# First images of both attentions: CLS keys cleared in the tokenizer, expert rows of two images fetched first, a new order of steps

## The chip, the cores and the metric

One Trainium2 chip, one core. The metric is the device time of one launch in microseconds (us), the median of several runs. Five engines work side by side, each with its own list of instructions: TensorE (PE; its weight loads are shown as PEld), VectorE (DVE), ScalarE (ACT), GpSimd (POOL) and SyncE (SP), which here only issues DMAs. They are ordered by semaphores alone: an instruction with `.then_inc(sem, n)` raises a semaphore when it is done, `wait_ge(sem, n)` holds an engine, and all that is behind it on that engine, until the semaphore stands at n.

## The reference

Sixteen images of 3 x 256 x 256 pass a small vision tower, in fp32:

```
h = tokenizer(x)                    # per image: three channels mixed by weights from edge and variance scores -> 256 rows of 256
h = concat([cls_tok, h])            # 257 tokens per image
h = h + attention0(layernorm(h))    # 16 query heads of 16, 4 key/value heads, rotary positions
h = h + experts(layernorm(h))       # 4 experts of width 1024, the best 2 per token, gated
h = h + attention1(layernorm(h))    # 16 heads, causal, position bias by head, projection biases
h = h + bit_ffn(layernorm(h))       # weights rounded to three levels, activations to 8 bits
```

## The kernel before, in words

The five parts are five stages, one after the other, each in a block of its own with its own on-chip tiles and semaphores (class `Scope`). `H` (the tokens, 128 partitions x 33 tiles x 256) and `ST` (sums for the layernorm) live through all of them. Tile 32 (`CLS`) of `H` holds the 16 CLS rows; images are two tiles of 128 rows each.

**Tokenizer** (`tokenizer`, line 94). All 16 images are kept in `X`. SyncE loads three planes per image (`load`, line 172), from the third image on in a hardware loop (`sp.Fori`), each image after the one two before it has landed. It then writes zeros to the experts' input rows in DRAM from the zeroed tile `ZERO` and waits for them. The engines work through the images with `image_loop`; VectorE's `mix` writes the tokens of image n into `H` one image later and raises `token`.

**Attention** (`attention`, line 593), called twice: "at0" with rotary positions, "at1" causal (`causal`). Each image passes four steps, and a loop `image_steps` (line 577) runs n from -3 to 16, in which every engine has its list of pieces for images n+3, n+2, n+1, n and n-1 (`rope_step` for at0, `causal_step` for at1). In the first three rounds most pieces are not alive, and `first(n)` adds the set-up. The chain that makes an image ready: ScalarE `normal` (normalized rows `XF`, fp16 high half `XNH`), GpSimd `normal_low` (`XNL`), TensorE `turn_normal`, ScalarE `normal_keep` (line 1046, `X16`), TensorE `project_queries` and `project_keys`, VectorE `rotate` and `rotate_keys`, ScalarE `queries_high` and `keys_high` (`RH`, `RKH`), GpSimd `queries_low` and `keys_low` (`RL`, `RKL`), and then SyncE's `query_stack` and `key_stack` (lines 839 and 854), which copy these halves into the operand stacks `QS` and `KS`, in 18 transfers per image in at0 and 12 in at1. TensorE's `cls_scores` and `scores` wait for the stacks.

Products are taken in halves: `WH` (`weights_high`, ScalarE) and `WL` (VectorE, line 1823) are the two fp16 parts of the weights `RAW`. `weights_high` waits for the semaphore `f_in`, which counts all of the first constants (`firsts_`), the weights among them.

The CLS rows of all images are treated at once. ScalarE writes their normalized halves, TensorE turns them (`cls_turn`), ScalarE keeps them (`cls_normal_keep`, line 1023, `XC`), TensorE makes `cls_products` from `XC`, `WH` and `WL`, VectorE takes these apart (`cls_columns`), SyncE stores the values to DRAM and waits for that store (`cls_values_out`, line 821) in its round n = -2, ahead of image 0's stacks. VectorE's `cls_stacks` fills blocks of `KBC`, `KBA` and `QBA`. `KBA` is 4 MB over all partitions and must be zero elsewhere: SyncE clears it by one transfer from a zeroed row `ZK` (line 819), the last thing before its rounds.

In at1 the experts' outputs are still to be added. GpSimd gathers them from DRAM by indirect DMAs: `cls_expert_rows`, `expert_rows(0)` at its start, `expert_rows(1)` in `first(-3)`, four per image, the others in its rounds, for image n+5 (line 880). The CLS rows share a buffer with image 1, so `expert_rows(1)` waits until VectorE has added them. VectorE's `experts_in` adds an image's rows and takes its statistics, ScalarE's `deviations` the root, VectorE's `row_scales` the scales. VectorE's `bias_rows` makes the position biases (`AUG`); SyncE puts four rows into them before it clears `KBA`, and `key_rows` copies them into the key stacks.

The functions that the diff touches:

## Time and profile before

| | us |
|---|---|
| median of 3 runs | 2002.91 (1999.51 to 2005.66) |
| the profiled execution | 2000.21 |
| its span | 1998.4 |
| PE busy | 1712.6 (86%) |
| DVE busy | 1206.2 (60%) |
| ACT busy | 1033.4 (52%) |
| POOL busy | 525.7 (26%) |

The profile shows one execution. Its times count from the start of the span. The page gives busy times of the engines; the windows split them by stretch: from:to, its length, then the busy us of PE, PEld, DVE, ACT and POOL (instructions in brackets), the TensorE clock that was granted (1.00 is 2.4 GHz, 0.50 is 1.2 GHz), the busy share of the 16 DMA engines and the GB/s that they moved. In a timeline a line holds one instruction or several like ones merged: start, busy time, engine (SPq is SyncE's queue), line of the kernel, operation, what it writes and reads, and in brackets how long the engine had been idle before and what ended that.

### The profile page before, as it was taken

The page shows a single profiled execution, that of the slowest core. Times are in us where ns is not written, and L with a number is a line of the kernel's source. Part 1 is how long each engine was busy: PE and PEld are TensorE (multiplying, and loading weights), DVE is VectorE, ACT ScalarE, POOL GpSimd, SP SyncE. Part 2 cuts the span into 40 slices and gives each one's busy share as a digit, 9 for nine tenths or more (in the row PEclk, how much of TensorE's full clock was granted, in tenths as well). Part 3 has the DMA queues.
Part 4 walks back from the last instruction along what each step waited for, and adds up shares of the span by engine and source line. Part 5 has one row for each costly group of instructions (what it writes and reads, how often), then busy time and mean ns, then how long its engine had stood idle before and what let it go on. Part 6 is the DMA issues. An engine that isn't in the chain of part 4 may idle for free. (4 is left out here: it accounts for less than half of the span.)

```text
span 1998.4 us, 48965 instructions
## 1 busy us (share of the span) xinstructions
PE 1712.6 (86%) x17746; PEld 1285.8 (64%) x17747; DVE 1206.2 (60%) x2524; ACT 1033.4 (52%) x1516; POOL 525.7 (26%) x549
## 2 busy tenths in 40 slices
PE   7999964999999754599999999998179999994697
PEld 6888843566666454488888888887146656652355
DVE  4888864778878556533333333331577777755897
ACT  5777752666665434333333333332146666643697
POOL 3333312222222058200000000000453344310586
PEclk9999986999999955699999999999589999997799
DMA  8910022111111046210110011100522222111011
GB/s 267 311 64 1 2 81 93 27 33 33 29 32 34 4 155 223 73 33 31 31 31 31 31 35 34 36 28 17 166 86 64 60 73 74 53 40 65 11 38 38
DMA packets 121130, 128.31 MB, mean 64 GB/s; under 512 B 16112, under 2 KB 108928, under 8 KB 120704
## 3 DMA queue, kind: packets, MB, share of 16 engines
q1 hardware_dynamic: 114688, 109.12, 17.2%
q0 software_dynamic: 6272, 16.85, 2.7%
q8 instruction: 116, 1.90, 0.4%
q14 instruction: 54, 0.44, 0.1%
HBM read 55.58 MB, written 39.39 MB: 48 GB/s over the span
## 5 line engine op out<-in xcount | busy, mean ns | idle before, releaser
L1737 DVE TENSOR_REDUCE at_MX<-at_BANKS 128x4 f32<-128x1024 f32 (+1 forms) x224 | 267.7, 1220 | 103.2 <-PE at_BANKS L1315 103.2
L2431 DVE SCALAR_TENSOR_TENSOR moe_HALF<-moe_P,moe_HALF 128x512 f32<-128x512 f32 x136 | 94.0, 692 | 385.5 <-PE moe_P L2238 385.5
L1091 ACT ACTIVATE at_PT<-at_BANKS 128x1024 f32<-128x1024 f32 (+1 forms) x256 | 227.1, 916 | 158.7 <-PE at_BANKS L1348 156.9
L2140 ACT ACTIVATE moe_HALF<-moe_P 128x512 f32<-128x512 f32 x136 | 81.2, 597 | 298.1 <-PE moe_P L2238 298.1
L2238 PE MATMUL moe_P<-moe_HALF,moe_W1H 128*128 128x256 f16 (+1 forms) x1152 | 190.0, 269 | 5.9 <-issue 4.2
L2251 PE MATMUL moe_PY<-moe_W2H,moe_HALF 128*128 x1088 | 190.8, 274 | 2.3 <-DVE moe_HALF L2435 2.3
L2238 PE MATMUL moe_P<-moe_HALF,moe_W3H 128*128 128x256 f16 (+1 forms) x1152 | 190.2, 267 | 0.0
L892 POOL DMA_INDIRECT at_YG<-moe_ys,SLOTI x2 | 1.7, 852 | 583.1 <-POOLq L66 582.8
L2238 PE MATMUL moe_P<-moe_HALF,moe_W1L 128*128 128x256 f16 (+1 forms) x576 | 153.3, 269 | 0.0
L2238 PE MATMUL moe_P<-moe_HALF,moe_W3L 128*128 128x256 f16 (+1 forms) x576 | 153.1, 267 | 0.0
L2251 PE MATMUL moe_PY<-moe_W2L,moe_HALF 128*128 x544 | 149.0, 274 | 0.0
L1370 PE MATMUL at_PO<-at_PT,at_V 128*32 128x256 f32 (+1 forms) x2048 | 123.4, 358 | 1.3 <-ACT at_PT L1091 1.2
L2238 PEld LDWEIGHTS moe_P<-moe_HALF,moe_W1H 128*128 x1152 | 107.6, 99 | 22.4 <-issue 10.4
L2238 PEld LDWEIGHTS moe_P<-moe_HALF,moe_W3H 128*128 x1152 | 109.3, 98 | 12.9
L2251 PEld LDWEIGHTS moe_PY<-moe_W2H,moe_HALF 128*128 128x128 f16 x1088 | 107.0, 98 | 15.6 <-issue 2.8
L2106 POOL DMA_INDIRECT moe_xs<-moe_HALF,moe_SLOTX x66 | 80.1, 1214 | 81.8 <-DVE moe_HALF L2299 62.0
L1315 PE MATMUL at_BANKS<-at_KS,at_QS 50*128 50x256 f16 (+1 forms) x1024 | 87.1, 263 | 11.4 <-DMA at_QS<-at_RL 5.4
L1348 PE MATMUL at_BANKS<-at_QS,at_KS 64*128 64x256 f16 (+1 forms) x1024 | 93.3, 260 | 3.3 <-DMA at_QS<-at_MT 2.0
L2146 ACT ACTIVATE moe_HALF<-moe_HALF 128x512 f16<-128x512 f32 x136 | 85.0, 625 | 20.5 <-DVE moe_HALF L2431 20.5
L1183 PE MATMUL at_BANKS<-at_X,at_WH 128*128 128x256 f16 (+1 forms) x512 | 93.6, 285 | 2.0 <-DVE at_R L1680 1.6
L2435 DVE TENSOR_TENSOR moe_HALF<-moe_HALF 128x512 f16<-128x512 f32 x136 | 93.1, 684 | 3.4
L1370 PEld LDWEIGHTS at_PO<-at_PT,at_V 128*32 128x32 f32 x2048 | 53.4, 109 | 52.8 <-issue 22.2
(416 smaller groups left out, 4234.9 us busy)
## 6 DMA issues: line engine op xcount, KB each, us to landing
moe_xs<-tok_ZERO SPq DMA_DIRECT2D x68, 256.0 KB, 2.6
tok_X<-in_x SPq DMA_DIRECT2D x48, 256.0 KB, 3.8
moe_RAW<-in_w SPq DMA_DIRECT2D x12, 1024.0 KB, 5.5
moe_ys<-moe_HALF SPq DMA_DIRECT2D x34, 256.0 KB, 2.2
at_KBA<-at_ZK SPq DMA_DIRECT2D x2, 4096.0 KB, 18.0
moe_XTF<-moe_xs SPq DMA_DIRECT2D x32, 256.0 KB, 2.7
at_QS<-at_RH SPq DMA_DIRECT2D x128, 32.0 KB
at_QS<-at_RH SPq DMA_DIRECT2D x64, 64.0 KB
```

Of the source, the lines that this page charges most:

```text
L1091: nc.scalar.activation(PT[:, p % 4, :, 0:w_], slots.at(f"T{p}")[:, :, 0:w_], ACT.Exp, scale=SCALE).then_inc(pt, 1)
L1183: mm = nc.tensor.matmul(out, a, b, start=(i == 0), stop=(i == n - 1), skip_group_check=True)
L1315: mm = nc.tensor.matmul(slot[:, i % 2, b0:b0 + width], QS[half(h, 50), m % 3, h // 2, c * P:(c + 1) * P], KS[half(h, 50), m % 3, kp(h // 2 ...
L1348: mm = nc.tensor.matmul(slot[:, i, c * KEY:c * KEY + KEY - q0], KS[half(h, 64), m % 3, kp(p), c * P:(c + 1) * P], QS[half(h, 64), m % 3, p ...
L1370: mm = nc.tensor.matmul(PO[u * VW:(u + 1) * VW, g, q0:KEY], V1[:, par, k, h if causal else g], PT[:, h // 2 % 4, u % 2, k * KEY:(k + 1) * ...
L1737: nc.vector.tensor_reduce(out, src, AX.X, ALU.max).then_inc(mx, 1)
L2140: nc.scalar.activation(SG[:, fp % 2], P13[:, fp % 2], ACT.Silu, scale=1.0 / WS).then_inc(sg, 1)
L2146: nc.scalar.activation(GH[:, par, 2 * fp:2 * fp + 2], GF[:, fp % 2].rearrange("p (f t) -> p f t", f=2), ACT.Copy).then_inc(gh, 1)
L2238: mm = nc.tensor.matmul(P13[:, b0 + fp % 2, i * BS + c * wide:i * BS + (c + 1) * wide], W[:, at], X[:, par, k, c * wide:(c + 1) * wide], s ...
L2251: mm = nc.tensor.matmul(PY[par][:, t * D:(t + 1) * D], G[:, par, f, t * P:(t + 1) * P], W[:, at], start=(n == 0), stop=(n == 3 * FC - 1), ...
L2431: nc.vector.scalar_tensor_tensor(out=GF[:, fp % 2], in0=P13[:, 2 + fp % 2], scalar=1.0 / WS, in1=SG[:, fp % 2], op0=ALU.mult, op1=ALU.mult ...
L2435: nc.vector.tensor_tensor(GL[:, par, 2 * fp:2 * fp + 2], GF[:, fp % 2].rearrange("p (f t) -> p f t", f=2), GH[:, par, 2 * fp:2 * fp + 2], ...
```

## The change

1. Six images' planes get a tile of their own, `planes`, which outlives the tokenizer. Its first 32 KB per partition, seen as fp16, are at0's `KBA` (`keys`, `cleared`). SyncE clears them in the tokenizer from `ZERO`, after the tokens of these six images are made, and waits for that at the end of the stage. at0 has no clearing, no `ZK` and no wait for one. SyncE's loop over the loads is written out, as the planes now lie in two tiles.
2. The weights have a semaphore of their own, `w_in`, and are the second transfer of both attentions.
3. at0: ScalarE's `weights_high` goes from `first(-2)` into round -3, between `normal(0)` and `normal_keep(0)`. VectorE makes `WL` first, before it waits for the other constants.
4. at1, GpSimd: `expert_rows(1)` goes ahead of the low half of the CLS rows. VectorE: experts of the CLS rows and image 0, then `WL`, then `bias_rows`, then the stacks; image 0's key rows are written in round -2. ScalarE: in round -3 `normal_keep(0)` and `cls_normal_keep` come ahead of `deviations(1)`.
5. at1, SyncE: `KBA` is cleared only once the expert rows of image 1 have landed (`yg[1]` at 96), after the bias rows as before.

The diff, without the changes that only pass the new tiles on or replace `X[:, n, c]` by `plane(n, c)`:

```diff
+        def plane(n, c):
+            return planes[:, n, c] if n < EARLY else XB[:, n - EARLY, c]
...
-            with sp.Fori(1, B // 2) as it:
-                for par in range(2):
-                    sp.wait_ge(x_in[par], it * 16 * CH)
-                    load(it * 2 + par, par)
+            for n in range(2, B):
+                sp.wait_ge(x_in[n % 2], n // 2 * 16 * CH)
+                load(n, n % 2)
...
-            sp.wait_ge(rows_zero, 16 * (ROWS // BS))
+            sp.wait_ge(token, EARLY)
+            sp.dma_start(keys.rearrange("p b q c -> p b (q c)"), ZERO[:].rearrange("p (b a) d -> p b (a d)", b=1).broadcast_to([P, B, NPAIR * P])).then_inc(rows_zero, 16)
+            sp.wait_ge(rows_zero, 16 * (ROWS // BS + 1))
...
-        KBA = s.sb("KBA", [P, B, NPAIR, P], F16)
-        ZK = s.sb("ZK", [P, NPAIR * P], F16)
+        KBA = s.sb("KBA", [P, B, NPAIR, P], F16) if causal else cleared
...
             sp.dma_start(ID[:], ident).then_inc(id_in, 16)
+            sp.dma_start(RAW[:], w.rearrange("(k p) f -> p k f", p=P)).then_inc(w_in, 16)
...
-            sp.wait_ge(zk, 1)
-            sp.dma_start(KBA[:]..., ZK[:]...).then_inc(kba_zero, 16)
+            if causal:
+                sp.wait_ge(yg[1], 96)
+                sp.wait_ge(zk, 1)
+                sp.dma_start(KBA[:]..., ZK[:]...).then_inc(kba_zero, 16)
...
             pool.tensor_copy(IDH[:], ID[:]).then_inc(idh, 1)
+            if causal:
+                expert_rows(1)
             pool.wait_ge(xc1, 2)
...
             def first(n):
-                if causal and n == -3:
-                    expert_rows(1)
...
             def weights_high():
-                act.wait_ge(f_in, NFIRST)
+                act.wait_ge(w_in, 16)
...
             def first(n):
-                if n == (-3 if causal else -2):
+                if causal and n == -3:
                     weights_high()
-                if n == -2:
+                if not causal and n == -2:
                     cls_normal_keep()
...
             def rope_step(n):
                 if alive(n + 3):
                     normal(n + 3)
+                if n == -3:
+                    weights_high()
...
             def causal_step(n):
...
+                if n == -3:
+                    normal_keep(0, 0)
+                    cls_normal_keep()
                 if alive(n + 4):
                     deviations(n + 4)
...
-                if alive(n + 3):
+                if n > -3 and alive(n + 3):
                     normal_keep(n + 3, (n + 1) % 2)
...
-                dve.wait_ge(kba_zero, 16)
+                if causal:
+                    dve.wait_ge(kba_zero, 16)
...
                 if n == -3:
-                    nc.vector.memset(ZK[:], 0.0).then_inc(zk, 1)
                     if causal:
-                        bias_rows()
+                        nc.vector.memset(ZK[:], 0.0).then_inc(zk, 1)
                         experts_in(-1)
                         experts_in(0)
                         row_scales(-1)
                         row_scales(0)
+                    dve.wait_ge(whigh, 1)
+                    nc.vector.scalar_tensor_tensor(out=WL[:], in0=RAW[:], scalar=WS, in1=WH[:], op0=ALU.mult, op1=ALU.subtract).then_inc(wlow, 1)
+                    if causal:
+                        bias_rows()
                     dve.wait_ge(f_in, NFIRST)
                     query_rows(0)
-                    key_rows(0)
-                    dve.wait_ge(whigh, 1)
-                    nc.vector.scalar_tensor_tensor(out=WL[:], in0=RAW[:], scalar=WS, in1=WH[:], op0=ALU.mult, op1=ALU.subtract).then_inc(wlow, 1)
+                    if not causal:
+                        key_rows(0)
                 if n == -2:
+                    if causal:
+                        key_rows(0)
                     query_rows(1)
                     key_rows(1)
                     cls_columns()
```

## Rows read from the trace of the kernel before

**Rows 1.** three windows of 25 us: two of the tokenizer, one of the first attention

```profile
50.00:75.00 25.00, 25.00 (x274) 20.37 (x273) 21.19 (x46) 17.54 (x28) 6.91 (x8) 1.00 0.93 313
...
125.00:150.00 25.00, 25.00 (x270) 20.33 (x269) 20.90 (x46) 16.86 (x27) 8.59 (x9) 1.00 0.01 2
...
425.00:450.00 25.00, 23.93 (x294) 15.37 (x290) 20.35 (x38) 17.27 (x27) 6.88 (x9) 1.00 0.12 34
```

**Rows 2.** timeline of SyncE's queue, first attention

```profile
291.40 0.70 SPq L819 DMA_DIRECT2D at_KBA<-at_ZK  x1
...
298.94 1.52 SPq L823 DMA_DIRECT2D at_vcd<-at_VCS  x1
...
309.98 5.38 SPq L849 DMA_DIRECT2D at_QS<-at_RH  x8
```

**Rows 3.** DMA issues of 250 to 345 us: count, KB each, us to landing

```profile
at_KBA<-at_ZK SPq DMA_DIRECT2D x1, 4096.0 KB, 18.4
...
at_vcd<-at_VCS SPq DMA_DIRECT2D x1, 4.0 KB, 11.0
```

**Rows 4.** timeline of the first attention's set-up, ScalarE, VectorE and TensorE

```profile
293.85 1.02 ACT L1051 ACTIVATE at_X<-at_BANKS 128x1024 f16<-128x1024 f16 x1 [2.42 <-PE at_BANKS L1246]
...
294.77 0.94 ACT L1021 ACTIVATE at_WH<-at_RAW 128x896 f16<-128x896 f32 x1
...
295.61 0.59 ACT L1025 ACTIVATE at_XC<-at_PO 128x512 f16<-128x512 f16 x1
...
294.73 0.91 DVE L1603 MEMSET at_QS<- 128x1024 uint32 x1 [5.86 <-DMA at_TRIGK<-in_trig_k]
...
297.24 0.22 PE L1183 MATMUL at_PO<-at_WH,at_XC 128*16 128x64 f16 x1 [3.00 <-DVE at_WL L1823]
...
304.01 0.63 ACT L1056 ACTIVATE at_RH<-at_R 128x512 f16<-128x512 f32 x1 [5.85 <-POOL at_R L934]
```

**Rows 5.** timeline of GpSimd and TensorE, before image 0's scores

```profile
318.26 0.24 POOL L965 COPY at_QBD<-at_QBA 128x64 f16<-128x64 f16 x1 [8.61 <-DVE at_QBA L1671]
...
323.85 0.57 PE L1284 MATMUL at_BANKS<-at_KBC,at_QS 128*128 128x2 f16 x16 [9.17 <-DMA at_KS<-at_RKL]
```

**Rows 6.** timeline of SyncE's queue, second attention

```profile
1415.11 0.71 SPq L819 DMA_DIRECT2D at_KBA<-at_ZK  x1
...
1449.98 2.91 SPq L846 DMA_DIRECT2D at_QS<-at_RH  x4
```

**Rows 7.** timeline of the second attention's set-up, VectorE, GpSimd and ScalarE

```profile
1406.92 2.99 DVE L1615 CAST at_AUG<-at_ROWK 128x2048 f16<-128x2048 f32 x1
...
1412.24 0.47 DVE L1562 SCALAR_TENSOR_TENSOR H<-at_YG,GAB,H 16x256 f32<-16x256 f32 x1
...
1420.57 1.76 DVE L1823 SCALAR_TENSOR_TENSOR at_WL<-at_RAW,at_WH 128x1536 f16<-128x1536 f32 x1
...
1432.55 1.30 DVE L1562 SCALAR_TENSOR_TENSOR H<-at_YG,GAB,H 128x256 f32<-128x256 f32 x2 [10.22 <-DMA at_YG<-moe_ys,SLOTI]
...
1441.16 0.41 DVE L1634 SCALAR_TENSOR_TENSOR at_VCS<-at_PO,at_BV 16x256 f32<-16x256 f32 x1 [1.95 <-PE at_PO L1183]
...
1406.65 0.96 POOL L887 DMA_INDIRECT at_YG<-moe_ys,SLOTI  x1 [0.30 <-issue]
...
1420.22 1.25 POOL L887 DMA_INDIRECT at_YG<-moe_ys,SLOTI  x1 [0.16 <-issue]
...
1449.27 0.61 ACT L1056 ACTIVATE at_RH<-at_R 128x512 f16<-128x512 f32 x1
```

**Rows 8.** DMA issues of 1398 to 1448 us, and two windows

```profile
at_KBA<-at_ZK SPq DMA_DIRECT2D x1, 4096.0 KB, 17.6
...
1410.00:1411.00 1.00, 0.00 (x0) 0.00 (x0) 0.93 (x3) 0.00 (x0) 0.05 (x1) 0.50 0.02 4
...
1416.00:1427.00 11.00, 0.03 (x1) 0.06 (x2) 6.11 (x16) 4.63 (x8) 6.67 (x7) 0.50 0.94 271
```

**Rows 9.** line 944 by itself: count, ns min/median/max, first to last start

```profile
L944 POOL TENSOR_TENSOR at_RL<-at_R,at_RH x32: 1146/1155/2202, 306.8 to 1775.2; 128x512 f16<-128x512 f32 x32
```

More of the change, by code:

```diff
@@ L26 @@
 CR = 16
+EARLY = 6
 F_LAP, F_SEVEN, F_LEFT, F_RIGHT, F_DIFF2, F_ONE = 0, 1, 2, 4, 6, 7
@@ L92, in _, with tokenizer @@
                     dve.sem_clear(sem)
-def tokenizer(nc, H, ST, XS, x, cls_tok, learn, bands, less, cw):
+def tokenizer(nc, H, ST, XS, planes, keys, x, cls_tok, learn, bands, less, cw):
     with ExitStack() as ctx:
         s = Scope(nc, ctx, "tok")
-        X = s.sb("X", [P, B, CH, 2, HW], F32)
+        XB = s.sb("X", [P, B - EARLY, CH, 2, HW], F32)
         BAND = s.sb("BAND", [P, 2, len(FILTERS), HW], F16)
@@ L173, in load @@
                 for c in range(CH):
-                    sp.dma_start(X[:, n, c], x_v[n, :, c]).then_inc(x_in[par], 16)
+                    sp.dma_start(plane(n, c), x_v[n, :, c]).then_inc(x_in[par], 16)
             load(0, 0)
@@ L230, in sigmoids @@
                     act.wait_ge(split, CR + k - 5)
-                    nc.scalar.activation(M[:, j], X[:, n, c], ACT.Sigmoid).then_inc(prob, 1)
+                    nc.scalar.activation(M[:, j], plane(n, c), ACT.Sigmoid).then_inc(prob, 1)
             def high(k, j):
@@ L254, in scale_first @@
                 act.wait_ge(weights, n + 1)
-                nc.scalar.activation(H[:, bass.ds(n * 2, 2), :], X[:, n, 0], ACT.Copy, scale=WT[:, n, 0:1]).then_inc(first_in, 1)
+                nc.scalar.activation(H[:, bass.ds(n * 2, 2), :], plane(n, 0), ACT.Copy, scale=WT[:, n, 0:1]).then_inc(first_in, 1)
             def step(n, par, first, last):
@@ L426, in mix @@
                     dve.wait_ge(mixed, n + 1)
-                nc.vector.scalar_tensor_tensor(out=H[:, two, :], in0=X[:, n, c], scalar=WT[:, n, c:c + 1],
+                nc.vector.scalar_tensor_tensor(out=H[:, two, :], in0=plane(n, c), scalar=WT[:, n, c:c + 1],
                                                in1=H[:, two, :], op0=ALU.mult, op1=ALU.add).then_inc(mixed if c == 1 else token, 1)
@@ L590, in alive, with attention @@
     return 0 <= m < B
-def attention(nc, stage, H, ST, w, wo, sel_q, sel_k, ident, blockdiag, stack_q, stack_k, rope=None, alibi=None, chosen=None):
+def attention(nc, stage, H, ST, w, wo, sel_q, sel_k, ident, blockdiag, stack_q, stack_k, rope=None, alibi=None, chosen=None, cleared=None):
     causal = alibi is not None
@@ L674, in attention @@
         NMR = s.sb("NMR", [P, NT], F32)
-        firsts_ = [(RAW[:], w.rearrange("(k p) f -> p k f", p=P)), (ROWQ[:], stack_q), (ROWK[:], stack_k)]
+        firsts_ = [(ROWQ[:], stack_q), (ROWK[:], stack_k)]
         consts = [(SELK[:], sel_k), (MBD[:], blockdiag), (RAWO[:], wo.rearrange("(k p) f -> p k f", p=P))]
@@ L691, in attention @@
             YG = s.sb("YG", [P, 2, 2, 2, D], F32)
+            ZK = s.sb("ZK", [P, NPAIR * P], F16)
             firsts_ += [(POS[:], pos), (SLC[:], slopes), (BCOL[:], bcols)]
@@ L715, in attention @@
         f_in = s.sem("first_consts_in")
+        w_in = s.sem("weights_in")
         c_in = s.sem("const_in")
@@ L2758, in vit_tower @@
         GAB = ctx.enter_context(nc.sbuf_tensor("GAB", [P, 2, NT], F32))
-        tokenizer(nc, H, ST, XS, x, cls_tok, learn, bands, less, cw)
-        attention(nc, "at0", H, ST, w_at0, wo_at0, sel_q, sel_k0, ident, blockdiag, stack_q0, stack_k, rope=(trig_q, trig_k))
+        with nc.sbuf_tensor("EARLY", [P, EARLY, CH, 2, HW], F32) as planes:
+            keys = planes[:].rearrange("p n c k w -> p (n c k w)").bitcast(F16)[:, 0:B * NPAIR * P].rearrange("p (b q c) -> p b q c", b=B, q=NPAIR)
+            tokenizer(nc, H, ST, XS, planes, keys, x, cls_tok, learn, bands, less, cw)
+            attention(nc, "at0", H, ST, w_at0, wo_at0, sel_q, sel_k0, ident, blockdiag, stack_q0, stack_k, rope=(trig_q, trig_k), cleared=keys)
         experts(nc, H, ST, XS, YS, SLOTI, GAB, ident, router_w, router_b, w1, w3, w2, moe_sq, moe_rows)
```

2 lines of the change are left out of this document (1 added, 1 removed).

## The prediction

> **What bounds the kernel now.** I read first the windows of 25 us over the whole span. They part the kernel into five stages: tokenizer to 286 us, first attention to 700, experts to 1396, second attention to 1835, the last feed-forward to the end. In the tokenizer TensorE is busy for 25 us of 25, with 274 matmuls in a window in which the DMA engines are 93% busy and 270 in one with 1%; in the middle of an attention TensorE is busy for 24 of 25 us at the full clock [rows 1]. Nothing in the change takes work from either. What is left are the first 40 to 70 us of each attention, where TensorE waits for a chain over all engines that makes image 0 ready. So the reading goes to the timelines of those two stretches, SyncE's queue first.
>
> First attention: SyncE issues the 4 MB clearing of the CLS keys at 291.40, the tiny store of the CLS values at 298.94, and its next instruction, the first query stack, only at 309.98 [rows 2]. The store of 4 KB took 11.0 us to land, and it landed at 309.9, together with the clearing (291.40 + 18.4 = 309.8) [rows 3]: on SyncE's queue it stood behind the 4 MB. Its source, the rounded queries of image 0, had been there since 304.01 + 0.63 = 304.64 [rows 4]. So 5.3 us are a wait for the clearing alone. Eighteen stack transfers are then issued one by one, and TensorE begins image 0's CLS scores at 323.85, 13.9 us after the first issue and after 9.17 us of idling for the last [rows 5]. All that follows on TensorE comes behind this instruction in its order, so a shift of 323.85 moves the stage.
>
> Ahead of it stands a second chain: VectorE waits to 294.73 for the last of the first constants, ScalarE's rounding of the weights runs from 294.77 to 295.71, behind the first image's kept normal rows, VectorE's low half of them after it (1.5 us at most), and TensorE's first CLS product, at 297.24, waited for that [rows 4].
>
> Second attention: VectorE does the bias rows, then adds the expert rows of the CLS rows and of image 0 from 1412.24, splits the weights at 1420.57, and then stands 10.22 us, to 1432.55, for the expert rows of image 1 [rows 7]. These were issued by GpSimd at 1420.22, into the clearing that SyncE had issued at 1415.11 [rows 6, 7] and that took 17.6 us to land, to 1432.7 [rows 8]. The root of image 1's variance stands in ScalarE's order ahead of keeping image 0's turned rows, so TensorE stood too. The first stack goes out at 1449.98 [rows 6], 0.1 us after its source (1449.27 + 0.61) [rows 7].
>
> **First attention, part by part.** The clearing leaves this stretch. It goes to the tokenizer, into the bytes of the first six images' planes, after image 5's tokens are made (by the seventh of 16 images, so near 7 x 286 / 16 = 125 us). There SyncE has only its last wait behind it, until 286. At the 18.4 us it takes here it ends before 160: hidden by more than 100 us of tokenizer; cost 0. Were it to slow the tokenizer's engines, it would be as the image loads do, and beside those TensorE did 274 matmuls in 25 us against 270 without them [rows 1]: nothing. The loads written out instead of in a loop are the same 42 in the same order and with the same waits: 0. The 0.5 us memset of the zero row goes, from a place where VectorE waits anyway: 0.
>
> The weights get their own semaphore and are rounded right after image 0's normal rows, in the 2.42 us in which ScalarE stood before 293.85 [rows 4]: from 291.4 to 292.4, instead of 294.77 to 295.7 (the transfer is the second on the queue; if it landed as late as the constants, the 1.8 us below are lost). Their low half then ends by 293.9 and needs VectorE before the constants come at 294.73, in time that was idle. TensorE's first CLS product next waits for the kept CLS columns, which ScalarE now does straight after image 0's kept rows (293.85 + 1.02 = 294.87) for 0.59, so near 295.45. It starts 1.8 us earlier (297.24 - 295.45). The projections, the rotation and the rounding of queries are a chain behind it on five engines, VectorE's stacks for images 0 and 1 are filled by 297.7, as the low half is gone from there, and the rounded queries come at 304.64 - 1.8 = 302.84.
>
> With no clearing on its queue the CLS values land by 302 (a 4 KB store, issued at 298.0). So the first stack goes out at 302.9 rather than 309.98: 7.1 us earlier (5.3 + 1.8). The issues behind it keep their spacing, and TensorE's wait ends at 323.85 - 7.1 = 316.8. What is late next: the CLS blocks. GpSimd copies the first of them at 318.26 for 0.24, at the end of a chain that starts from the same projections and so moves by 1.8 only, to 316.7 [rows 5]. The two meet within 0.1 us. Term of the first attention: 7.0 us; floor 5.3, were the 1.8 lost; ceiling 8, if TensorE's clock rises earlier with it.
>
> **Second attention.** VectorE's order becomes: experts of CLS and image 0, low half of the weights, bias rows, stack 0, experts of image 1, the key stacks. The start is now set by the rows of image 0, whose last gather is issued at 1406.65 + 0.96 = 1407.6 [rows 7]. When it lands no row shows. At 1410 the DMA engines fall to 2% [rows 8], so it has landed by then; I take 1409.6. The lower end is 1407.6; the upper, were the few bytes left still of it, 1412.24, where it was used without a wait. Image 0's part now starts at 1414.39 (after 2.15 us for the CLS rows, which fit in ahead); so the low half of the weights moves from 1420.57 by 4.4 to 1416.2, ends 1418.0 (1.76), and the bias rows, 5.4 us from 1406.82 to 1412.24, end at 1423.4. The four bias row transfers and the clearing follow on SyncE: the clearing was issued 2.9 us after the bias rows' end and now goes at 1426.3, 11.2 us later than before.
>
> GpSimd issues the gathers of image 1 at 1410 rather than at 1420.22, before the clearing, so VectorE's wait of 10.22 us goes. VectorE's own path: 1423.4, the query stack 1.2, experts of image 1 and its scales 4.8 (from 1432.55 the same instructions last to 1437.4), three more stack fills of 0.7 to 1.2, together 2.6, then CLS columns at 1432.0 instead of 1441.16. From there to the rounded queries it was 1449.88 - 1441.16 = 8.7: 1440.7, a gain of 9.2.
>
> But the wait removed in the first attention comes back here. SyncE issues the CLS values (ready near 1432.5) behind the clearing and waits for them before the first stack. The clearing lands at 1426.3 + 17.6 = 1443.9 [rows 8]; the first stack then goes at 1444.0 and not 1449.98: 6.0 us. This is the later of the two, so I take 6.0. If the clearing ran as in the first attention (its 4 MB moved at 400 GB/s against 271 in the window here [rows 8]), VectorE's 9.2 would decide. If image 0's rows land at 1412.24, all is 2.6 later: 3.4. Behind the first stack the stage follows as before. The GpSimd gathers of image 2 now fall beside the clearing; they are needed at 1433.6 and may come up to 4 us late, inside SyncE's wait.
>
> VectorE's 2.99 us cast of the bias rows [rows 7] now falls beside GpSimd's low half of image 0 and its gathers; a GpSimd subtraction that lasts 1155 ns in the median has taken 2202 [rows 9]. The Trainium skill (SBUF — State Buffer, Who interferes with whom) says that the two share a port pair held for a whole instruction, and that such a cast keeps GpSimd from writing the descriptors of its gathers. By that rule image 0's turn comes some 3 us later, near 1424 on TensorE, and the gathers of image 2 too; the sum by it stays 6.0, as CLS columns are not read before 1432, and it would fall to about 3 if those gathers land at 1438 or later.
>
> **Sum.** 7.0 + 6.0 = 13.0 us. The profiled execution took 2000.21 us (span 1998.4), so 1987.2. The median of the runs shown is 2002.91, 2.7 above it; by that base it is 1989.9. I give 1989.
>
> **Rivals.** (a) VectorE decides in the second attention, not the clearing: gain 7.0 + 9.2 = 16.2, some 1986. For it: the clearing ran faster in the first attention; against: 271 GB/s also in the stretch in which no gather was moved. (b) The clearing and image 2's gathers hold each other up, as the gathers of image 1 did for 10.22 us, and the second attention gives back all or most of its gain: 7 + 1 = 8, some 1994. (c) The first attention gains only the wait (5.3) or nothing, as the CLS blocks' chain moves with something I have not seen: total 6 to 7, some 1996. (d) Slower: TensorE's clock. In both starts it is granted 0.5 and at full only once the images follow each other closely; an image in the middle has 24 us of TensorE work in 25 at full clock [rows 1], and at half it takes some 20 more. If the new pattern of gaps leaves one image more at half speed in one stage, the change costs 20 - 13 = 7: 2010. It decides from 13 us of TensorE work that fall to half clock. Against it: the gap before 323.85 shrinks, none grows in the first attention; in the second one opens between CLS products and keys, but before the images begin.
>
> **How the numbers follow.** Forecast (sum within 3 us) 0.50; (a) 0.18; (b) 0.14; (c) 0.11; (d) 0.05; 0.02 for what I have not thought of, on the slow side half. A measurement of this kernel tells about 0.3%, 6 us, from no change. Forecast and (a) are faster; of (b), 8 us, three quarters; of (c) half: 0.84 in all, which I lower to 0.82. Same 0.13, slower 0.05. The range holds (a) with its noise below, 1981, and (b) and most of (c) above, 1997.
>
> **What would show it.** Right: in the first attention the first query stack leaves at about 303 and TensorE's first CLS scores are 7 us earlier, counted from the stage's start; the tokenizer still ends at 285 to 286; in the second attention the clearing is issued 26.5 us after the stage's start (1399.8 now) instead of 15.3, VectorE has no wait for gathers of image 1, and SyncE stands behind the CLS values for some 3 us until the first stack, 44 us after the start instead of 50. Wrong: a tokenizer longer by more than 1 us; SyncE waiting for rounded queries in the second attention (then (a)); a VectorE wait for image 2's gathers past 1438 (b); a first window at full clock that comes an image later (d).

## The result, and the profile after

The changed kernel takes 1993.04 us (median of nine runs, 1984.94 to 1998.88); the kernel before, on the same chip, 2005.05 us (nine runs, 1999.51 to 2010.17). The ratio is 0.9939, 95% interval 0.9922 to 0.9955: 12.0 us faster; by the interval the gain is between 9.0 and 15.6 us. The forecast was a gain of 13.0 us.

The profiled executions show less of it: a span of 1992.0 against 1998.4 us, 6.4 us. Why this differs from the medians is the matter of the last experiment. First, step by step, what the profile after says; as before, times in a stage are counted from its first DMA (the identity matrix), at 285.77 us in the first attention and 1398.63 in the second.

**The tokenizer.** Windows of the changed kernel's tokenizer, with and without the clearing (the columns of [rows 1]):

```profile
50.00:75.00 25.00, 25.00 (x275) 20.30 (x273) 20.73 (x46) 18.24 (x28) 7.78 (x9) 1.00 0.94 316
...
125.00:150.00 25.00, 25.00 (x272) 20.34 (x271) 20.86 (x47) 16.45 (x27) 7.76 (x9) 1.00 0.60 169
150.00:175.00 25.00, 25.00 (x272) 20.30 (x271) 20.83 (x44) 19.32 (x30) 9.90 (x11) 1.00 0.01 2
```

The 4 MB now fall into the second window, at 169 GB/s, and TensorE does 272 matmuls with them and 272 without. The stage ends at 285.8 us, before at 286.2. The clearing costs nothing there. The DMA issues of the changed kernel, in the tokenizer and in the first attention:

```profile
EARLY<-tok_ZERO SPq DMA_DIRECT2D x1, 4096.0 KB, 16.9
...
at_vcd<-at_VCS SPq DMA_DIRECT2D x1, 4.0 KB, 1.5
```

The store that took 11.0 us behind the clearing [rows 3] takes 1.5 without it.

**First attention.** SyncE's queue, then the timelines of ScalarE, VectorE, GpSimd and TensorE of the changed kernel:

```profile
298.56 0.33 SPq L831 DMA_DIRECT2D at_vcd<-at_VCS  x1
304.63 5.40 SPq L857 DMA_DIRECT2D at_QS<-at_RH  x8
...
290.68 0.95 ACT L1029 ACTIVATE at_WH<-at_RAW 128x896 f16<-128x896 f32 x1 [0.19 <-DMA at_RAW<-in_w_at]
...
293.83 0.59 ACT L1033 ACTIVATE at_XC<-at_PO 128x512 f16<-128x512 f16 x1
...
299.23 0.73 DVE L1700 TENSOR_TENSOR at_T<-at_BANKS,at_TRIG 128x256 f32<-128x256 f32 x2
...
301.30 0.91 DVE L1616 MEMSET at_QS<- 128x1024 uint32 x1 [0.16 <-issue]
302.13 0.62 DVE L1639 CAST at_KS<-at_ROWK 128x1024 f16<-128x1024 f32 x1
...
299.97 0.74 POOL L921 COPY at_VBD<-at_MBD 128x256 f32<-128x256 f32 x2 [7.36 <-DMA at_SELQ<-in_sel_q]
300.67 3.20 POOL L944 TENSOR_TENSOR at_R<-at_T 128x512 f32<-128x512 f32 x1
...
303.91 0.63 ACT L1064 ACTIVATE at_RH<-at_R 128x512 f16<-128x512 f32 x1 [7.53 <-POOL at_R L944]
...
318.08 0.56 PE L1297 MATMUL at_BANKS<-at_KBC,at_QS 128*128 128x2 f16 x16 [5.56 <-DMA at_KS<-at_RKL]
```

The first stack goes out as soon as its source is rounded (304.63 against 303.91 + 0.63 = 304.54): the wait for the clearing is gone, as forecast. The weights are rounded at 290.68 and the CLS columns kept at 293.83, also in the order forecast and 0.7 and 1.0 us before the times forecast (0.4 of it is the stage's earlier start). But this lead of the second chain is gone two rows later: VectorE has both products of the rotation done by 299.96, and GpSimd starts their sum at 300.67, behind two copies for which it had waited for the last constant, and then takes 3.20 us for it, where it took 1.26 in the kernel before. Its sum overlaps VectorE's fill of the third stack (memset and cast, 301.30 to 302.75). Counted from the stage's start, the first stack leaves at 18.9 us instead of 23.8: 4.9 and not 7.1. TensorE's CLS scores start at 32.3 instead of 37.7: 5.4.

**Second attention.** SyncE's queue and the clearing's landing in the changed kernel, then GpSimd, VectorE and ScalarE:

```profile
1426.34 0.71 SPq L827 DMA_DIRECT2D at_KBA<-at_ZK  x1
1432.58 0.34 SPq L831 DMA_DIRECT2D at_vcd<-at_VCS  x1
1443.67 2.58 SPq L854 DMA_DIRECT2D at_QS<-at_RH  x4
...
at_KBA<-at_ZK SPq DMA_DIRECT2D x1, 4096.0 KB, 17.2
...
1418.06 2.06 POOL L932 TENSOR_TENSOR at_XNL<-at_XF,at_XNH 128x512 f16<-128x512 f32 x1 [2.67 <-ACT at_XNH L1051]
...
1409.86 0.88 DVE L1575 SCALAR_TENSOR_TENSOR H<-at_YG,GAB,H 128x256 f32<-128x256 f32 x2 [2.19 <-DMA at_YG<-moe_ys,SLOTI]
...
1417.88 1.23 DVE L1628 CAST at_AUG<-at_ROWK 128x2048 f16<-128x2048 f32 x1
...
1424.71 0.86 DVE L1575 SCALAR_TENSOR_TENSOR H<-at_YG,GAB,H 128x256 f32<-128x256 f32 x2
...
1432.14 0.41 DVE L1647 SCALAR_TENSOR_TENSOR at_VCS<-at_PO,at_BV 16x256 f32<-16x256 f32 x1
...
1434.11 0.86 DVE L1575 SCALAR_TENSOR_TENSOR H<-at_YG,GAB,H 128x256 f32<-128x256 f32 x2
...
1438.83 0.61 ACT L1064 ACTIVATE at_RH<-at_R 128x512 f16<-128x512 f32 x1
...
1454.85 1.23 DVE L1751 TENSOR_REDUCE at_MX<-at_BANKS 128x8 f32<-128x1024 f32 x1 [2.54 <-PE at_BANKS L1328]
```

VectorE no longer stands 10.22 us for image 1's expert rows [rows 7] (1424.71 has no idle time before it), nor for image 2's (1434.11). It reaches the CLS columns at 1432.14; the forecast had 1432.0. And SyncE stands, as forecast, behind its own clearing: the rounded queries are there at 1439.44, the clearing lands at 1426.34 + 17.2 = 1443.5, the first stack goes at 1443.67. That is 45.0 us after the stage's start instead of 50.2: 5.2 us for the 6.0 forecast. The first reduction of row maxima, which starts image 0, comes 56.2 us after the start (1454.85). In the kernel before, VectorE's timeline has it at

```profile
1462.63 1.22 DVE L1737 TENSOR_REDUCE at_MX<-at_BANKS 128x8 f32<-128x1024 f32 x1
```

62.9 us after that stage's start at 1399.77: a gain of 6.6 us.

### The profile page after: what moved, and what is told of

Its sections match the earlier page's. It is cut to its first block and busy times, and to the rows that moved or that the text cites. A ratio compares the mean times of both kernels' runs of the same rounds, so it can differ in the third digit from the quotient of the medians.

```text
span 1992.0 us, 48845 instructions
## 1 busy us (share of the span) xinstructions
PE 1719.8 (86%) x17730; PEld 1289.4 (65%) x17747; DVE 1205.5 (61%) x2523; ACT 1034.0 (52%) x1516; POOL 525.2 (26%) x549
## 5 line engine op out<-in xcount | busy, mean ns | idle before, releaser
L2269 PEld LDWEIGHTS moe_PY<-moe_W2H,moe_HALF 128*128 128x128 f16 x1088 | 107.0, 98 | 15.6 <-issue 2.8
## 6 DMA issues: line engine op xcount, KB each, us to landing
EARLY<-tok_ZERO SPq DMA_DIRECT2D x1, 4096.0 KB, 16.9
```

What stands on the lines that cost most here:

```text
L2269: mm = nc.tensor.matmul(PY[par][:, t * D:(t + 1) * D], G[:, par, f, t * P:(t + 1) * P], W[:, at], start=(n == 0), stop=(n == 3 * FC - 1), ...
```

## The experiments

Each kernel differs from the changed one by the diff shown. Ratios are to the kernel before, run on the same chip; "first stack" and "first image" (ScalarE's first copy of an image's output, line 1104 of the changed kernel) are from the profiles, counted from the stage's start.

**Each half alone.** The first kernel keeps the new tokenizer and first attention and puts the second attention back; the other does the reverse. Their diffs are those of the change, cut in two; of the first kernel what decides is:

```diff
-                sp.wait_ge(yg[1], 96)
-            if causal:
-                expert_rows(1)
+                if causal and n == -3:
+                    expert_rows(1)
...
                     if causal:
                         nc.vector.memset(ZK[:], 0.0).then_inc(zk, 1)
+                        bias_rows()
```

and of the second:

```diff
-        KBA = s.sb("KBA", [P, B, NPAIR, P], F16) if causal else cleared
+        KBA = s.sb("KBA", [P, B, NPAIR, P], F16)
...
+            sp.dma_start(KBA[:].rearrange("p b q c -> p b (q c)"), ZK[:].rearrange("p (b c) -> p b c", b=1).broadcast_to([P, B, NPAIR * P])).then_inc(kba_zero, 16)
```

> The changed kernel with the second attention's steps put back to the order before (clearing of its CLS keys without the wait for gathers, gathers of image 1 in round -3, bias rows first). Theory (the two attentions gain apart from each other, in their first images, and the profile of the changed kernel shows each): the first attention's first query stack leaves 18.9 us after the stage's start (before 23.8) and the second's 50.2 after its start, as before; the time falls by what the first attention keeps, about 5 of the 12 us: 0.9975 of before. Rival (the first attention's gain is given back later in the stage, as the one profile shows with a stage only 0.7 us shorter): the ratio is 0.9995 and the stage lasts 413 to 414.5 us again.

> The kernel before with only the second attention's new order (own semaphore for the weights, gathers of image 1 first, clearing after them, bias rows after the weights). Theory: the second attention's first query stack leaves 45.0 us after the stage's start instead of 50.2, that stage is 5 us shorter, and the first attention is as before (first stack at 23.8 us); ratio about 0.9975. Rival (all of the gain sits here): ratio 0.994.

First attention only: 1998.69 us (ten runs) against 2006.14, ratio 0.9960 (0.9942 to 0.9977), 8.0 us. Second only: 1999.22 (five runs), ratio 0.9969 (0.9953 to 0.9984), 6.2 us. Together 14.2 us by the ratios; the whole change gained 12.0. With intervals of 3 us on either side this is a sum without an interaction that could be told, and the two terms of the forecast, 7.0 and 6.0, lie inside them. The first kernel's first attention lasted 414.2 us in its profile, the length that the rival in its expectation named; but that rival's ratio, 0.9995, lies outside the interval, and the table below shows how little the length of one execution says. The first kernel's profile has the long sum too:

```profile
298.67 3.41 POOL L941 TENSOR_TENSOR at_R<-at_T 128x512 f32<-128x512 f32 x1 [1.00 <-DVE at_T L1698]
...
299.51 0.91 DVE L1614 MEMSET at_QS<- 128x1024 uint32 x1 [0.16 <-issue]
```

**The clearing of the second attention on ScalarE's queue.** It tells whether SyncE's wait behind the clearing is what holds the second attention.

```diff
-            if causal:
-                sp.wait_ge(yg[1], 96)
-                sp.wait_ge(zk, 1)
-                sp.dma_start(KBA[:].rearrange("p b q c -> p b (q c)"), ZK[:].rearrange("p (b c) -> p b c", b=1).broadcast_to([P, B, NPAIR * P])).then_inc(kba_zero, 16)
...
+                if n == -3:
+                    act.wait_ge(yg[1], 96)
+                    act.wait_ge(zk, 1)
+                    act.dma_start(KBA[:].rearrange("p b q c -> p b (q c)"), ZK[:].rearrange("p (b c) -> p b c", b=1).broadcast_to([P, B, NPAIR * P])).then_inc(kba_zero, 16)
```

> The changed kernel with the second attention's clearing of the CLS keys issued on ScalarE's queue, behind image 0's normal rows, instead of on SyncE's. Theory (SyncE stands behind the CLS values because their store is queued behind the 4 MB): the clearing goes out near 18 to 20 us after the stage's start, the store lands within 4 us of its issue, SyncE then waits for the rounded queries (40.8 us after the start in the changed kernel's profile), and the first stack leaves at 41 instead of 45.0: 4 us gained in that stage, ratio to before about 0.992. Rival (the DMA engines' bandwidth holds the store, whatever the queue): the store lands with the clearing, and the first stack leaves when that ends. Second rival: the bias rows' transfers and the gathers of image 2 come later beside the clearing and VectorE waits for them: no gain.

1992.48 us (four runs), ratio 0.9936 (0.9910 to 0.9961): as the change. ScalarE's queue of this kernel, its SyncE queue and VectorE:

```profile
1414.13 0.70 ACTq L1151 DMA_DIRECT2D at_KBA<-at_ZK  x1
...
1424.35 1.83 SPq L823 DMA_DIRECT2D at_AUG<-at_AL  x1
...
1435.52 0.33 SPq L827 DMA_DIRECT2D at_vcd<-at_VCS  x1
1442.49 1.94 SPq L850 DMA_DIRECT2D at_QS<-at_RH  x3
...
1432.74 0.70 DVE L1637 COPY at_KS<-at_AUG 128x2048 f16<-128x2048 f16 x1 [2.71 <-DMA at_AUG<-at_AL]
```

The wait did go: the clearing started 12 us earlier, and SyncE then waited only for its source. But 0.5 us were won (first stack at 44.5 us). The clearing now ran beside the bias row transfers, whose issues took 1.7 to 1.8 us each instead of 0.7, and VectorE stood 2.71 us for the last of them. So the second rival of the expectation came true: moved to another queue, the 4 MB held other small transfers instead, and the time is that of the change.

**The third stack of the first attention behind the CLS blocks.** It takes VectorE's 1.5 us of filling away from GpSimd's sum.

```diff
-                    query_rows(2)
-                    key_rows(2)
+                    if causal:
+                        query_rows(2)
+                        key_rows(2)
                     dve.wait_ge(whigh, 2)
...
                     cls_stacks()
+                    if not causal:
+                        query_rows(2)
+                        key_rows(2)
```

> The changed kernel with the fill of the third query and key stack in the first attention moved behind the CLS blocks on VectorE, so that it no longer falls beside GpSimd's sum of image 0's rotated queries. Theory (the 1.8 us that the earlier weights should have given were lost because this sum took 3.20 us instead of 1.26, held off by VectorE's 0.91 us memset and 0.62 us cast beside it): the sum takes 1.3 to 1.7 us, the first stack leaves near 17.2 us after the stage's start instead of 18.9, TensorE's first CLS scores 1.5 to 1.9 us earlier. Rival (it was held by something else, the constants that came late): the sum still takes 3.2 us and nothing moves.

1989.39 us (four runs), ratio 0.9917 (0.9901 to 0.9934). GpSimd and SyncE of this kernel:

```profile
299.07 1.26 POOL L944 TENSOR_TENSOR at_R<-at_T 128x512 f32<-128x512 f32 x1 [0.40 <-DVE at_T L1700]
300.29 0.72 POOL L949 TENSOR_TENSOR at_RK<-at_TK 64x256 f32<-64x256 f32 x1
...
301.09 5.40 SPq L857 DMA_DIRECT2D at_QS<-at_RH  x8
```

The sum is back at 1.26 us and the first stack leaves 16.3 us after the start, 7.5 before that of the kernel before: the forecast of 7.1 is reached. But it is reached without this edit too. The kernel with the clearing on ScalarE's queue, and the one with the moved wait (below), fill the third stack where the change does, and in their profiles the first stack also leaves at 16.3 us. GpSimd, VectorE and SyncE of the one with the moved wait, whose first attention began at 284.87:

```profile
299.13 1.26 POOL L945 TENSOR_TENSOR at_R<-at_T 128x512 f32<-128x512 f32 x1
300.35 1.66 POOL L950 TENSOR_TENSOR at_RK<-at_TK 64x256 f32<-64x256 f32 x1
...
299.98 0.91 DVE L1617 MEMSET at_QS<- 128x1024 uint32 x1 [0.16 <-issue]
...
301.14 5.40 SPq L858 DMA_DIRECT2D at_QS<-at_RH  x8
```

Here the fill lengthens the sum of the keys (1.66 us instead of 0.72), for which the first stack does not wait. In the first kernel of this section, with the same order, it lengthened that of the queries to 3.41 us. The rows differ by little: the sum of the queries was held where the memset began 0.63 us after it (the change) and 0.84 us after it (each half alone), and not where it began 0.85 (here) and 0.93 us after it (clearing on ScalarE's queue). So with the fill in its old place the 2 us are lost in some executions, in four of six profiles with the earlier weights; with the fill moved they were lost in none of four.

How much of the time this explains is open. The kernel here has the ratio 0.9917, the one with the clearing on ScalarE's queue, on the same chip, 0.9936; both steps below have 0.9912, the moved wait, which differs from them in the fill alone, 0.9932. That is some 4 us each time, with intervals that overlap. Yet in the profiles the first stack leaves at 16.3 us on both sides of each pair. What the fill's new place gives behind the first stack, no row here shows.

**The earlier weights undone.** On top of the last kernel, ScalarE rounds the weights in round -2 again and VectorE makes their low half behind the first stack.

```diff
                 if not causal and n == -2:
+                    weights_high()
                     cls_normal_keep()
...
-                if n == -3:
-                    weights_high()
...
                     if not causal:
                         key_rows(0)
+                        weights_low()
```

> In at0 the third stack is filled behind the CLS blocks (so that GpSimd's sum of the rotated queries has the port to itself) and the early conversion of the weights is undone: ScalarE rounds them in round -2 behind image 0's kept transpose, VectorE makes their low half behind image 0's query and key rows, as in the kernel before. This prices the term that my forecast took for the earlier weights (1.8 us of 7.0 in at0), which the changed kernel did not show: its first stack came 4.93 us earlier in the stage, and 7.5 earlier with the third stack moved. If the term is real and was only hidden by the port, the first query stack is here at 18.0 to 18.5 us after the stage's start instead of 16.28. If the earlier weights give nothing, it is at 16.3 here too. In all 1990 to 1993.

1996.62 us (six runs), ratio 0.9941 (0.9915 to 0.9968). The two rows that answer to those of the kernel above:

```profile
301.67 1.26 POOL L944 TENSOR_TENSOR at_R<-at_T 128x512 f32<-128x512 f32 x1 [2.54 <-DVE at_T L1699]
...
303.69 5.40 SPq L857 DMA_DIRECT2D at_QS<-at_RH  x8
```

The stage began at 285.25, so the first stack leaves at 18.4 us: the earlier weights are worth 2.2 us where nothing stands in GpSimd's way. The term of 1.8 us was real, and the profiles of the changed kernel lost it beside VectorE's fill. The time of the whole, 1996.62 us, lies 3.6 us above my expectation; its second attention, the same program as in the change, started its images 3 us later here than in the other profiles, for a reason that I did not find.

**The wait for the CLS values behind the stacks.** The store stays where it is, and SyncE waits for it only ahead of image 0's value rows.

```diff
                 sp.dma_start(VCD[:, :], VCS[:]).then_inc(vc_out, 16)
-                sp.wait_ge(vc_out, 16)

             def cls_values(m, par):
+                if m == 0:
+                    sp.wait_ge(vc_out, 16)
                 after(sp, vbd, m - 1)
```

> In both attentions SyncE starts the store of the CLS values where it did, but waits for it only ahead of image 0's CLS value rows, that is behind image 0's stacks. My theory of at1: after the change the stack's issues sit behind a wait, not behind work: the rounded queries were ready 40.8 us after the stage's start and the first stack DMA was issued at 45.04, because SyncE stood at the store, which the 4 MB clearing holds. Without that wait the first issue comes at 41 to 42 (the clearing still holds the transfers themselves until about 45, since they share its queue), the stack's 12 us of issuing are done 3 to 4 us earlier, and at1 (stage length 431.7) falls to 428 to 430. Rival A: VectorE is the next bound (its CLS blocks end at 1450.7 and the row maxima wait 2.54 us for TensorE at 1454.85): then at most those 2.5 us come back, at1 429 to 430. Rival B: the transfers, held by the clearing, decide: then the first issue moves and at1 does not, 431 to 432. at0: its clearing is gone, its store takes 1.4 us and is not waited for any more, so its first stack moves by 0 to 1 us. Total against the full change: -2 to -4 us by my theory, 0 by rival B.

1992.92 us (seven runs), ratio 0.9932 (0.9914 to 0.9950). SyncE's queue, ScalarE and VectorE of its second attention, which began at 1396.83:

```profile
1425.27 0.71 SPq L827 DMA_DIRECT2D at_KBA<-at_ZK  x1
1431.50 0.34 SPq L831 DMA_DIRECT2D at_vcd<-at_VCS  x1
1438.45 3.92 SPq L855 DMA_DIRECT2D at_QS<-at_RH  x4
...
1437.76 0.61 ACT L1065 ACTIVATE at_RH<-at_R 128x512 f16<-128x512 f32 x1
...
1449.69 0.76 DVE L1724 SCALAR_TENSOR_TENSOR at_V<-at_BANKS,at_BV 128x256 f32<-128x256 f32 x2
1451.15 1.21 DVE L1752 TENSOR_REDUCE at_MX<-at_BANKS 128x8 f32<-128x1024 f32 x1
```

The first stack goes at 41.6 us instead of 45.0, 3.4 earlier, at the moment it is ready. The row maxima start at 54.3 instead of 56.2, only 1.9 earlier, and without a wait: VectorE comes to them straight from its other work, of which the row above them is a part. That is rival A of the expectation: VectorE is the next bound. In the times the step is within the scatter (1992.92 against 1993.04 and 1995.07).

**Both steps together**, run twice, on two chips:

> The previous kernel's moved wait and, in at0, the third stack filled behind the CLS blocks (the run before showed 409.6 us for at0 with it, 1989.4 in all). If the two gains are of different stages they add: first query stack at 16 us after at0's start and 41 to 42 after at1's, at1 at 428 to 430, in all 1986 to 1988. If at0's 4 us of the run before were the scatter of its image periods, the sum is 1988 to 1990.

> The kernel with both later steps (SyncE's wait for the value store behind the stacks, third stack of at0 behind the CLS blocks) again, in five rounds, for whether it beats the changed kernel: it was 1987.7 against 1992.9 and 1995.1 of the changed kernel and the one with the moved wait alone. I expect 1986 to 1990 and a ratio of 0.990 to 0.993 to the kernel before; a ratio at or above 0.994 would say that the two steps gain nothing over the change.

1987.70 us (six runs), ratio 0.9912 (0.9884 to 0.9939), and 1989.24 (six runs), ratio 0.9912 (0.9892 to 0.9932). This is 17.7 us by the ratio, some 5 more than the change; nearly all of it comes with the third stack's new place (0.9917 by itself), though the intervals of all these ratios overlap.

**What the first attention gives back.** In the first profile after, its images begin 6.0 us earlier (72.3 us after the start instead of 78.3), and the stage is only 0.7 us shorter. So the change was run again with a profile, twice, and the kernel before twice.

> The changed kernel itself, for the scatter of at0: in the first profile at0 took 413.8 us, only 0.7 less than before, although its first image came 5 to 6 us earlier, while nine timed runs differed by 12 us. If what at0 gave back there is scatter of one execution (image periods of 21.0 to 24.6 us, and a fall of the granted clock in the last image), this profile has at0 at 408 to 411 and a span of 1987 to 1990. If it is a fixed cost of the change, at0 is again at 413 to 415.

> The kernel before, unchanged, for the end of at0. In all eight profiles of kernels whose at0 starts its images earlier, the last three images of at0 (from the 13th output copy to the 16th) took 61.5 to 67.9 us and the granted clock fell to 0.5 to 0.7 for some microseconds once to three times between 620 and 690 us, behind stretches in which TensorE was busy only half; in the two profiles whose at0 is the old one they took 60.7 and 60.9 with the clock at 1.00 throughout. Theory A: the falls come with the new phase of at0's images, so here too there is none (60 to 61 us, at0 414 to 415). Theory B: they strike any execution by chance, and the old at0 was lucky twice: then one of the two repeats shows a fall and an at0 of 416 to 420, and the kernel's median, 5 us above its profiled time, is explained.

> The same once more: theory A again no fall between 620 and 690 us, theory B a fall in this one or the one before.

> The changed kernel a third time, beside the two repeats of the kernel before: both theories expect the first output copy at 72 us after at0's start (78 before); theory A one to three falls of the clock between 620 and 690, theory B perhaps none (at0 then 409 to 411).

The repeat of the change in rounds gave 1995.07 us (ten runs), ratio 0.9938 (0.9922 to 0.9955); its first attention took 417.0 us in the profile, longer than either reading of its expectation. The stages of all profiles (us; "last three" is from the 13th image's output copy to the 16th's; the second attention of every kernel is counted with the program that it has there):

```
first attention            first stack  first image  last three  whole
before                     23.8         78.3         60.7        414.5
before, again              24.0         78.5         68.5        422.9
before, again              23.7         78.2         66.8        424.8
second attention only      23.5         78.1         60.9        415.3
changed                    18.9         72.3         63.7        413.8
changed, again             19.4         72.2         67.9        417.0
changed, again             19.2         73.6         64.2        414.5
first attention only       18.3         71.3         66.2        414.2
clearing on ScalarE        16.3         70.2         66.3        414.6
moved wait                 16.3         70.1         63.4        413.0
third stack later          16.3         70.1         63.4        409.6
both steps                 16.3         70.6         61.5        408.2
both steps, again          16.4         70.7         60.4        406.0
third stack, weights back  18.4         71.6         63.9        414.5

second attention           first stack  first image  whole
before (4 profiles)        49.7 to 50.2 99.5-103.0   436.1-441.2, mean 438.4
changed (6 profiles)       45.0 to 45.7 92.9-96.6    429.9-435.9, mean 432.5
clearing on ScalarE        44.5         93.7         432.5
moved wait (3 profiles)    41.1 to 41.6 90.4-92.5    429.2-430.2, mean 429.7
```

The kernel before had a lucky execution in its first profile: its two repeats took 8.4 and 10.3 us more in the first attention with the same first image, 7.8 and 6.1 of them in the last three images. What happened there, three windows of it and of its first repeat show (columns as in [rows 1]; the third to last is TensorE's granted clock):

```profile
625.00:650.00 25.00, 22.97 (x274) 15.66 (x272) 20.18 (x44) 12.68 (x19) 4.63 (x6) 1.00 0.12 32
650.00:675.00 25.00, 19.66 (x241) 12.12 (x238) 18.64 (x40) 11.67 (x17) 0.72 (x1) 1.00 0.02 6
670.00:685.00 15.00, 10.71 (x128) 5.58 (x126) 4.13 (x12) 8.52 (x10) 0.00 (x0) 1.00 0.01 3
```

```profile
625.00:650.00 25.00, 22.20 (x255) 14.28 (x251) 18.04 (x36) 12.65 (x19) 4.63 (x6) 0.93 0.11 30
650.00:675.00 25.00, 22.14 (x240) 13.92 (x240) 18.24 (x40) 10.48 (x15) 0.73 (x1) 0.86 0.04 9
670.00:685.00 15.00, 11.79 (x103) 6.99 (x98) 7.99 (x22) 5.23 (x6) 0.00 (x0) 0.80 0.01 2
```

In the first, TensorE keeps its full clock over the last images; in the second, it falls to the lower level for some microseconds three times (in windows of 5 us the granted clock is 0.66 from 630, 0.50 from 655 and 0.50 from 680), each behind a stretch in which TensorE was partly idle (busy for 3.24, 3.48 and 2.48 of the 5 us before), and its instructions in these stretches take near twice as long: the same PV products of line 1370, 1.07 us at 677.60 in the one, took 1.93 at 683.64 in the other. Such falls are in both repeats of the kernel before, in neither of the other two profiles with the old first attention, and in nine of the ten with the new one, from one to three of them: the same program has them or not, so they are scatter of an execution, and not made by the change. Whether the new one has them more often, 14 profiles don't tell. That was theory B, and my theory A, that they came with the change, fell. With the means of the profiles (419.4 before over the four, 415.1 changed over three) the first attention gains 4.3 us, and 4.9 with all six profiles that have the new first attention with the fill in its old place (mean 414.5); with profiles that scatter by 4 to 10 us this says no more than the timed 8.0 does. The three with the fill moved and the weights early lasted 406.0 to 409.6, but the fourth kernel with the fill moved, the weights back, took 414.5.

## Why the prediction was right, and where not

The profile's own step (a clearing hidden in the tokenizer, a store freed from behind 4 MB, VectorE's wait removed, SyncE's wait moved to the second attention) came out as worked. The total did too, 12.0 for 13.0, but it can't tell the steps apart: with an interval from 9.0 to 15.6 us it would look right with or without the 2 us that one step lost. That step failed, and one was off in size.

- **Clearing in the tokenizer, cost 0**: 272 matmuls beside it as without it. Right.
- **The wait for the clearing, 5.3 us**: gone; the first stack leaves with its source. Right.
- **The earlier weights, 1.8 us: this step failed** ("the rounded queries come at 304.64 - 1.8 = 302.84"; they came at 304.54). I moved the chain behind them as one piece over five engines. On GpSimd, though, it stood behind copies that wait for the last constant, and moved ahead it met VectorE's filling of the third stack. In all three profiles of the change one GpSimd instruction on this path takes some 2 us more than usual: the sum (3.20 instead of 1.26) in one, the two copies ahead of it in the others (2.30 and 2.59 instead of 0.74). Run without that fill beside it, the term is there: 2.2 us. It is no fixed cost: in two profiles of kernels with the fill in the same place the sum took 1.26 us, and the first stack left 7.5 us earlier, by the wait (5.3) and the 2.2 together. What I had not priced was the meeting. In the kernel before the fill ran at 304.8, behind the sum of the queries, and lengthened only that of the keys (2.11 us).
- **The CLS blocks' chain and the first stack meet within 0.1 us**: the block's copy came at 316.07 and the scores at 318.08, not bound by it: here the stack's last transfer decided ([5.56 <-DMA at_KS<-at_RKL]).
- **Second attention, 6.0 us**: the clearing decides, as said, at 45.0 us instead of 44 (issued 27.7 us after the start rather than 26.5, landing in 17.2 rather than 17.6; the later issue begins with image 0's expert rows, which VectorE had 11.2 us after the start, at 1409.86, where I had taken 9.8). The wait of SyncE, forecast at 3 us, was 4.2. First stack 5.2 us earlier, row maxima 6.6. The mechanism is right and the size nearly so. The whole stage gained 5.9 us in the means of four and six profiles.
- **Rival (a)**, VectorE decides: no; SyncE waited 4.2 us after the rounded queries. With that wait moved, VectorE is next, and of the 3.4 us only 1.9 came through, so (a) might also have earned less than its 9.2.
- **Rival (b)**, image 2's gathers: VectorE had no wait for them at 1434.11. No.
- **Rival (c)**: the first attention gained only the wait. Its mechanism is the half that did happen (4.9 us of lead at the first stack); its time, 1996, was too high, since 5.3 was its own bound and the second attention gave its 6.
- **Rival (d)**, the clock: falls of the granted clock went with up to 8 us more in the last images of a first attention, but in both kernels.

GpSimd's subtraction at 1418.06 took 2.06 us against 1155 ns, the median of one of the same size [rows 9], beside VectorE's cast at 1417.88 (1.23 us). The Trainium skill (SBUF — State Buffer, Who interferes with whom) says that VectorE and GpSimd share a port pair that one holds for a whole instruction while the other is blocked. By that rule I had put image 0's turn 3 us later, near 1424; it cost 0.9 us, and ScalarE kept the turned rows at 1421.31. The rule bore more on the first attention, where I did not apply it: there a GpSimd instruction took some 2 us more beside VectorE's fill, a memset and a cast, on the path that sets the first stack.

## What to carry to other kernels

A chain that crosses engines does not move as one piece: for each engine on it, look what the instruction will stand behind and run beside once it is earlier, and expect that a meeting of two instructions within tenths of a microsecond happens in some executions and not in others; work without a deadline (here a buffer fill) belongs behind the critical instruction of the engine that shares a port with it. The 4 MB transfer here made the small store behind it on its queue as late as itself (11.0 us instead of 1.5), and on another queue it still slowed those beside it (issues of 1.7 to 1.8 us instead of 0.7): place it where nothing small is awaited, and put a wait only in front of the instruction that needs it. One profile of a kernel whose executions scatter by 10 us is not a base for stage differences of 5: take the mark nearest to the edit (first stack, first image), and repeat the profile of the kernel before as well.

## What the runs showed of the hardware

- A memset of VectorE can hold GpSimd, and not only the cast behind it. In the repeat of the change, GpSimd's two small copies (0.74 us as a rule) ran from 300.64 for 2.30 us, while VectorE's memset ran from 300.90 and the cast behind it from 301.73; had the memset not held them, they would have ended at 301.4, ahead of the cast. The sum of the keys in the kernel before is alike: it ran from 304.69 for 2.11 us instead of 0.72, beside a memset from 304.78 and a cast from 305.61. An overlap alone does not do it: the sum at 299.13 above ran 0.4 us into a memset and took its usual 1.26 us. The rows of the repeat:

```profile
300.64 2.30 POOL L921 COPY at_VBD<-at_MBD 128x256 f32<-128x256 f32 x2 [8.26 <-DMA at_SELQ<-in_sel_q]
...
300.90 0.91 DVE L1616 MEMSET at_QS<- 128x1024 uint32 x1 [0.16 <-issue]
301.73 0.62 DVE L1639 CAST at_KS<-at_ROWK 128x1024 f16<-128x1024 f32 x1
```

- A fall of TensorE's clock is a matter of one execution: the same program kept the full clock from 625 to 685 us once and lost it for stretches in two repeats, and its first attention took 414.5 us in the one and 422.9 and 424.8 in the two others.
- The 4 MB clearing took 16.9 us in the tokenizer, 18.3 to 18.6 in the first attention of the kernel before (three profiles), 17.0 to 17.8 in the second attention on SyncE's queue, and 19.0 beside the bias rows from ScalarE's.
